# Paired score maxima, a split constant and a new order of steps in a four-layer attention and expert kernel

## What was changed

- A step s1 now covers two heads: TensorE fills two banks of VectorE's ring, and VectorE takes the maxima of both heads by one instruction over the two banks where they are neighbours in the ring; where the first is the ring's last bank, it takes two instructions. The four banks of VectorE are one tensor for that.
- The unrouted constant is computed in four steps of two experts, in banks of ScalarE's ring and with copies by ScalarE; the rest of the arithmetic moves to a step unrouted_c of VectorE. silu(b1) is made at the first expert instead of ahead of the constant.
- The last step y4 of batch 3 clears its bank with a product of zeros and adds the constant and the shared expert before it waits for GpSimd's sum of the experts; only the transposes of that sum come behind the wait.
- ORDER is new, with 51 fillers in place of 32.

```diff
-    "s1": (0, 1), "max1": (1, 0), ...
+    "s1": (0, 2), "max1": (1, 0), ...
-    "unrouted": (0, 1), "unrouted_t": (1, 0),
+    "unrouted": (1, 0), "unrouted_c": (0, 0), "unrouted_t": (1, 0),
...
 ORDER = """
-stat:0.0 xn:0.0 k:0.0 norm:0.0 q:0.0 v:0.0 stat:1.0 gates:0.0 k:1.0 xn:1.0 v:1.0+1 norm:1.0+2 plan_a:0.0 s1:0.0
-s1:0.1+1 s1:0.2 s1:0.3 q:1.0 s1:0.4 s1:0.5 plan_b:0.0 s1:0.6 s1:0.7 max1:0.0+1 stat:2.0 s1:1.0+3 stat:3.0 s1:1.1
-st1:0.0+1 plan_c:1.0 st1:0.1 s1:1.2 st1:0.2 st1:0.3 st1:0.4 s1:1.3 st1:0.5 s1:1.4+1 st1:0.6 s1:1.5 s1:1.6 s1:1.7
-st1:0.7 u:0.0 pv1:0.0 max1:1.0 pv1:0.1 heads1:0.0+1 k:2.0 plan_c:0.0+1 v:2.0+1 o1:0.0 st1:1.0 st1:1.1 xn:2.0
...
-shared:0.0 pv1:3.0 y2:1.0 gate_t:0.0 pv1:3.1 stat:1.2 wide:0.0 plan_c:2.0 heads1:3.0 wide:0.1 up:0.0 up:0.1
-unrouted:0.0 o1:3.0 up:0.2 wide:0.2 y1:3.0 qkv2:2.0 stat:3.1 xn:1.2 xn:3.1 down:0.0 down:0.1 down:0.2+1 norm:3.1
...
-down:2.5 gate_t:3.0 up:2.7 wide:3.0 down:2.6 wide:3.1 up:3.0 up:3.1 down:2.7 up:3.2 wide:3.2 down:3.0 down:3.1 up:3.3
-down:3.2 wide:3.3 up:3.4 up:3.5 down:3.3 down:3.4 up:3.6 up:3.7 down:3.5 down:3.6 down:3.7 y4:2.0+1 y4:3.0
+stat:0.0 xn:0.0 k:0.0 stat:1.0 norm:0.0+1 q:0.0+1 v:0.0 k:1.0 xn:1.0 v:1.0+3 norm:1.0+2 plan_a:0.0 s1:0.1+1 s1:0.3
+q:1.0 s1:0.5 plan_b:0.0 s1:0.7 gates:0.0 max1:0.0+1 stat:2.0 plan_c:1.0 stat:3.0 s1:1.1+3 st1:0.0+1 st1:0.1 st1:0.2
+st1:0.3 st1:0.4 s1:1.3 st1:0.5 st1:0.6 s1:1.5+1 s1:1.7 st1:0.7 u:0.0 pv1:0.0+1 max1:1.0 pv1:0.1 heads1:0.0+1 k:2.0
+v:2.0+1 plan_c:0.0+1 o1:0.0 st1:1.0 st1:1.1 xn:2.0 y1:0.0 depool:0.0 norm:2.0 st1:1.2 stat:0.1 st1:1.3 depool:1.0
...
+gate:0.0 shared:0.0 pv1:3.0 y2:1.0 gate_t:0.0 pv1:3.1 wide:0.0 stat:1.2 plan_c:2.0 heads1:3.0 xn:1.2 wide:0.1 up:0.0
+up:0.1+1 o1:3.0 unrouted:0.0 down:0.0 y1:3.0 qkv2:2.0 up:0.2 stat:3.1 xn:3.1 down:0.1 wide:0.2 norm:3.1 up:0.3
+norm:1.2 route:3.0 s2:2.0 s2:2.1 down:0.2+1 scale2:2.0 y3:1.0 up:0.4 unrouted:0.1 down:0.3 scale2:2.1 wide:0.3 up:0.5
+stat:1.3 scale2:2.2 unrouted:0.2 xn:1.3 pt2:2.0+1 up:0.6 pt2:2.1 unrouted:0.3 scale2:2.3 pt2:2.2 pt2:2.3 up:0.7
...
+wide:3.1 up:3.0 up:3.1 down:2.7 up:3.2 wide:3.2 down:3.0 up:3.3 down:3.1 down:3.2 wide:3.3 up:3.4 up:3.5 down:3.3
+down:3.4 up:3.6 up:3.7 down:3.5 down:3.6 y4:2.0 down:3.7 y4:3.0+1
 """
...
-        dve_banks = [stack.enter_context(nc.psum_tensor(f"dve_bank{i}", [P, 512], F32)) for i in range(DVE_RING)]
+        dve_psum = stack.enter_context(nc.psum_tensor("dve_banks", [P, DVE_RING, 512], F32))
...
@@ TensorE
                 elif what == "s1":
-                    j, pair = divmod(i, PAIRS)
-                    if i == 0:
+                    if i == 1:
...
-                    bank = take_dve(nd)
-                    lo, hi = 64 * j, 64 * j + ROW_MAX
-                    for t in range(TT):
-                        mm = pe.matmul(bank[:, t * T:(t + 1) * T], qstack[lo:hi, b % 2, pair, t * P:(t + 1) * P],
-                                       kstack[lo:hi, b % 2, pair, :], start=True, stop=True)
-                    mm.then_inc(dve_full, 1)
+                    for m, head in enumerate((i - 1, i)):
+                        j, pair = divmod(head, PAIRS)
+                        bank = take_dve(nd + m)
+                        lo, hi = 64 * j, 64 * j + ROW_MAX
+                        for t in range(TT):
+                            mm = pe.matmul(bank[:, t * T:(t + 1) * T], qstack[lo:hi, b % 2, pair, t * P:(t + 1) * P],
+                                           kstack[lo:hi, b % 2, pair, :], start=True, stop=True)
+                        mm.then_inc(dve_full, 1)
...
                 elif what == "unrouted":
-                    pe.wait_ge(silu_b1_done, 1)
-                    bank = take_dve(nd)
-                    for e in range(E):
+                    if i == 0:
+                        pe.wait_ge(silu_b1_done, 1)
+                    bank = take_act(na)
+                    for e in (2 * i, 2 * i + 1):
                         mm = pe.matmul(bank[:, e:e + 1], X("w2")[:, e * D:(e + 1) * D], silu_b1[:, e:e + 1],
                                        start=True, stop=True)
-                    mm.then_inc(dve_full, 1)
+                    mm.then_inc(act_full, 1)
...
+                    tail = b == B - 1
+                    if tail:
+                        pe.matmul(bank[:, 0:TT * D], gT[:, b, 0:P], zeros[:], start=True, stop=False)
+                    else:
+                        pe.wait_ge(prod_read, E * (b + 1))
...
+                    if tail:
+                        for t in range(TT):
+                            shared_part(t)
+                        pe.wait_ge(prod_read, E * (b + 1))
+                        for t in range(TT):
+                            mm = routed_part(t, t == TT - 1)
...
@@ ScalarE
+                    if k == 0:
+                        act.activation(silu_b1[:], X("b1"), ACT.Silu).then_inc(silu_b1_done, 1)
...
                 elif what == "unrouted":
-                    act.wait_ge(we_in, 16)
-                    act.activation(silu_b1[:], X("b1"), ACT.Silu).then_inc(silu_b1_done, 1)
+                    act.copy(unrouted_f[:, 2 * i:2 * i + 2], bank[:, 2 * i:2 * i + 2]).then_inc(act_done, 1)
...
@@ VectorE
                 elif what == "s1":
-                    dve.tensor_reduce(mx[:, b, :, i], bank[:].rearrange("p (t s) -> p t s", t=TT), AX.X, ALU.max
-                                      ).then_inc(dve_done, 1)
+                    if n % DVE_RING < DVE_RING - 1:
+                        dve.wait_ge(dve_full, n + 2)
+                        dve.tensor_reduce(mx[:, b, :, i - 1:i + 1].rearrange("p t h -> p h t"),
+                                          dve_psum[:, n % DVE_RING:n % DVE_RING + 2].rearrange("p h (t s) -> p h t s", t=TT),
+                                          AX.X, ALU.max).then_inc(dve_done, 2)
+                    else:
+                        for m in range(2):
+                            dve.wait_ge(dve_full, n + m + 1)
+                            dve.tensor_reduce(mx[:, b, :, i - 1 + m], dbank(n + m)[:].rearrange("p (t s) -> p t s", t=TT),
+                                              AX.X, ALU.max).then_inc(dve_done, 1)
...
@@ GpSimd, step gates
+                    link(pool.memset(zeros[:].bitcast(F32), 0.0))
```

More of the change, by code:

```diff
@@ L58 @@
     "stat": (0, 0), "xn": (0, 0), "norm": (1, 0),
-    "s1": (0, 1), "max1": (1, 0), "st1": (1, 0), "pv1": (1, 0), "heads1": (0, 1), "o1": (1, 0), "y1": (0, 1),
+    "s1": (0, 2), "max1": (1, 0), "st1": (1, 0), "pv1": (1, 0), "heads1": (0, 1), "o1": (1, 0), "y1": (0, 1),
     "route": (0, 1), "qkv2": (3, 0), "s2": (2, 0), "scale2": (0, 0), "pt2": (0, 1), "pv2": (1, 0), "y2": (0, 1),
@@ new lines @@
+st1:1.4 st1:1.5 norm:0.1 xn:0.1 st1:1.6 st1:1.7 consts:0.0 q:2.0 pv1:1.0 route:0.0 pv1:1.1+1 xn:3.0 v:3.0 heads1:1.0
+s1:2.1+3 o1:1.0 k:3.0 y1:1.0 s1:2.3 norm:3.0 q:3.0+3 stat:1.1 qkv2:0.0 xn:1.1 s1:2.5 s2:0.0 norm:1.1+3 s1:2.7
+depool:3.0 max1:2.0 s2:0.1 scale2:0.0 scale2:0.1 route:1.0 pt2:0.0+3 depool:2.0 st1:2.0 scale2:0.2 st1:2.1 pt2:0.1
+pt2:0.2+1 st1:2.2 scale2:0.3 st1:2.3 st1:2.4 pv2:0.0 s1:3.1 st1:2.5 pt2:0.3 st1:2.6+1 st1:2.7 pv1:2.0 pv1:2.1 pv2:0.1
+heads1:2.0 y2:0.0 o1:2.0 stat:0.2 s1:3.3 s1:3.5 qkv2:1.0 s1:3.7 xn:0.2 y1:2.0 norm:0.2 max1:3.0 s2:1.0 s2:1.1
@@ new lines @@
+scale2:1.0 scale2:1.1 st1:3.0 stat:2.1 pt2:1.0+3 scale2:1.2 y3:0.0 pt2:1.1 xn:2.1 st1:3.1+1 stat:0.3 st1:3.2 pv2:1.0
+norm:2.1 scale2:1.3 pt2:1.2 pt2:1.3 st1:3.3 st1:3.4 route:2.0 st1:3.5 st1:3.6 st1:3.7+1 xn:0.3 norm:0.3 pv2:1.1
+gate:0.0 shared:0.0 pv1:3.0 y2:1.0 gate_t:0.0 pv1:3.1 wide:0.0 stat:1.2 plan_c:2.0 heads1:3.0 xn:1.2 wide:0.1 up:0.0
+up:0.1+1 o1:3.0 unrouted:0.0 down:0.0 y1:3.0 qkv2:2.0 up:0.2 stat:3.1 xn:3.1 down:0.1 wide:0.2 norm:3.1 up:0.3
+norm:1.2 route:3.0 s2:2.0 s2:2.1 down:0.2+1 scale2:2.0 y3:1.0 up:0.4 unrouted:0.1 down:0.3 scale2:2.1 wide:0.3 up:0.5
@@ new lines @@
+stat:1.3 scale2:2.2 unrouted:0.2 xn:1.3 pt2:2.0+1 up:0.6 pt2:2.1 unrouted:0.3 scale2:2.3 pt2:2.2 pt2:2.3 up:0.7
+pv2:2.0 down:0.4 down:0.5 down:0.6 norm:1.3 pv2:2.1 gate:1.0 qkv2:3.0 unrouted_c:0.0 plan_c:3.0 down:0.7 y2:2.0
+unrouted_t:0.0+1 gate_t:1.0+1 stat:2.2 s2:3.0+1 s2:3.1 wide:1.0+1 wide:1.1 scale2:3.0 y4:0.0 up:1.0 xn:2.2 up:1.1
+norm:2.2 scale2:3.1 scale2:3.2 pt2:3.0+1 pt2:3.1 pt2:3.2+1 down:1.0 wide:1.2 scale2:3.3 down:1.1 up:1.2 y3:2.0
+stat:2.3 up:1.3 up:1.4 down:1.2 wide:1.3 pt2:3.3 pv2:3.0 norm:2.3 pv2:3.1 xn:2.3 gate:2.0 up:1.5+1 down:1.3 y2:3.0
@@ new lines @@
+stat:3.2 down:1.4 up:1.6 shared:1.0 gate_t:2.0 up:1.7 wide:2.0 down:1.5 wide:2.1 down:1.6 down:1.7 up:2.0 up:2.1+1
+norm:3.2 xn:3.2 down:2.0 wide:2.2 y4:1.0 y3:3.0 up:2.2 stat:3.3 down:2.1 up:2.3 up:2.4 norm:3.3 xn:3.3 wide:2.3 up:2.5
+down:2.2 gate:3.0 down:2.3 shared:2.0 down:2.4 up:2.6 shared:3.0+1 down:2.5 gate_t:3.0 up:2.7 wide:3.0 down:2.6
+wide:3.1 up:3.0 up:3.1 down:2.7 up:3.2 wide:3.2 down:3.0 up:3.3 down:3.1 down:3.2 wide:3.3 up:3.4 up:3.5 down:3.3
+down:3.4 up:3.6 up:3.7 down:3.5 down:3.6 y4:2.0 down:3.7 y4:3.0+1
@@ L215, in flamingo @@
```

(36 more changed lines are left out.)

## The program it belongs to

```python
x = x + tanh(g_xattn[0]) * cross_attention(ctx, layernorm(x))   # attention 1: 8 heads of 16, masked softmax
x = x + tanh(g_ffn[0])   * routed_attention(layernorm(x))       # 4 of 16 heads of 64, picked per batch
x = x + tanh(g_xattn[1]) * depool(layernorm(x), ctx, lens)      # scan with constant decay, gathered, plus a projection
x = x + tanh(g_ffn[1])   * experts(layernorm(x))                # 8 experts, 2 per token, plus a shared expert

# attention 1
scores = einsum('bthd,bshd->bhts', q, k) / sqrt(16)
scores = where(mask == 0, -inf, scores)
attn = softmax(scores, axis=-1)

# experts: for every expert e, with xs = token * routing weight
h  = silu(xs @ w1[e].T + b1[e]);  x2 = h @ w2[e].T + b2[e];  x3 = xs @ w3[e].T + b3[e]
y += sum(x2 * x3 * (idx == e))
z  = (silu(xt @ sw1.T) * (xt @ sw2.T)) @ sw3.T
```

## Baseline

| what | value |
|---|---|
| median of 3 runs (lowest to highest) | 223.34 us (223.33 to 226.06) |
| profiled execution, its own time | 222.16 us |
| span of its trace | 220.2 us |
| mean granted TensorE clock | 0.961 |
| TensorE busy | 194.0 us (88%) |
| VectorE busy | 151.0 us (69%) |
| ScalarE busy | 107.1 us (49%) |
| GpSimd busy | 60.7 us (28%) |

### One profiled run, no edit

One profiled execution on the slowest core, in us unless ns is written; L12 is line 12 of the kernel. 1 busy time (PEld: TensorE's weight loads), 2 busy tenths in 40 slices (PEclk: granted clock), 3 DMA queues, 4 the chain that ended last, 5 costly groups with the idle time before them and its releaser, 6 DMA issues.

```text
span 220.2 us, 3942 instructions
## 1 busy us (share of the span) xinstructions
PE 194.0 (88%) x1211; PEld 149.7 (68%) x1211; DVE 151.0 (69%) x471; ACT 107.1 (49%) x285; POOL 60.7 (28%) x101
## 2 busy tenths in 40 slices
PE   0769999688958989987898997999999999999994
PEld 0656666465746675866565884858888688788884
DVE  7488947396773883679857177767998586675541
ACT  2100019447104576347674247948574763595540
POOL 7167030424204000202202041221404063224451
PEclk9995569999999999999999699999999999999999
DMA  6964259122024020000011000200000000000001
GB/s 199 334 194 146 73 156 378 47 72 76 18 59 141 16 44 18 3 1 0 1 39 37 3 0 20 54 3 0 0 27 0 1 0 4 24 0 0 0 3 48
DMA packets 16631, 12.33 MB, mean 56 GB/s; under 512 B 8548, under 2 KB 15940, under 8 KB 16484
## 3 DMA queue, kind: packets, MB, share of 16 engines
q1 hardware_dynamic: 14476, 6.90, 11.1%
q10 hardware_dynamic: 2136, 5.19, 6.7%
HBM read 8.32 MB, written 0.52 MB: 40 GB/s over the span
## 4 chain that ended last, share of the span: by engine, by line
PE 61%; DVE 21%; issue 5%; SPq 3%; DMA 3%; ACT 3%; POOL 3%; ACTq 0%; DVEq 0%; POOLq 0%
PE dve_bank L709 5%; PE act_bank L692 5%; PE act_bank L693 5%; DVE nm L1005 4%; PE dve_bank L539 3%; DVE xn L921 3%; PE act_bank L639 3%; PE dve_bank L629 3%; PE act_bank L555 3%; PE act_bank L604 2%; PE act_bank L492 2%; PE act_bank L565 2%; PE dve_bank L459 2%; DMA cT<-ctx_features 2%; PE act_bank L620 2%
## 5 line engine op out<-in xcount | busy, mean ns | idle before, releaser
L1149 POOL TENSOR_TENSOR ctok<-ctok,cT 128x256 f32<-128x256 f32 x28 | 20.4, 730 | 40.9 <-DVE cT L1062 39.6
L979 DVE TENSOR_REDUCE mx<-dve_bank 128x2 f32<-128x512 f32 x32 | 20.7, 682 | 9.3 <-PE dve_bank L539 9.3
L828 ACT ACTIVATE hx<-act_bank,we 128x256 f32<-128x256 f32 x32 | 15.2, 475 | 23.6 <-PE act_bank L693 23.5
L1099 POOL TENSOR_SCALAR veps<-mv 128x2 f32<-128x2 f32 x16 | 3.1, 194 | 77.4 <-DVE mv L913 77.1
L779 ACT ACTIVATE pT<-act_bank 128x512 f32<-128x512 f32 x32 | 17.3, 600 | 10.1 <-PE act_bank L555 9.8
L692 PE MATMUL act_bank<-xw,we 128*128 128x256 f32 x64 | 19.8, 391 | 0.2 <-DVE xw L1055 0.2
L693 PE MATMUL act_bank<-xw,we 128*128 128x256 f32 x64 | 19.5, 387 | 0.0
L1062 DVE SCALAR_TENSOR_TENSOR cT<-dve_bank,we,hx 128x256 f32<-128x256 f32 x32 | 14.8, 479 | 6.3 <-PE dve_bank L709 6.2
L709 PE MATMUL dve_bank<-hx,we 128*128 128x256 f32 x64 | 18.2, 387 | 0.1
L808 ACT ACTIVATE p<-act_bank,nm 128x256 f32<-128x256 f32 x32 | 14.7, 484 | 4.9 <-DVE nm L1005 4.9
L829 ACT ACTIVATE hx<-act_bank,we 128x256 f32<-128x256 f32 x32 | 15.0, 470 | 0.0
(11 more groups left out here) (184 smaller groups left out, 443.4 us busy)
## 6 DMA issues: line engine op xcount, KB each, us to landing
we<-pack_e ACTq DMA_DIRECT2D x1, 1936.0 KB, 10.8
kstack<-parts SPq DMA_DIRECT2D x12, 128.0 KB, 2.1
qstack<-parts SPq DMA_DIRECT2D x12, 128.0 KB, 2.1
w2h<-head_weights SPq DMA_DIRECT2D x16, 96.0 KB, 2.3
cT<-ctx_features SPq DMA_DIRECT2D x4, 256.0 KB, 4.2
ctok<-ctx_tokens ACTq DMA_DIRECT2D x1, 1024.0 KB, 6.3
wb<-pack_b ACTq DMA_DIRECT2D x1, 594.5 KB, 7.3
xs<-x_tokens SPq DMA_DIRECT2D x4, 128.0 KB, 3.6
```

What stands on the lines that cost most here:

```text
L828: act.activation(hx[:, k % EXPERT_BUFS, 0, :], bank[:, 0:T], ACT.Silu, bias=X("b1")[:, i:i + 1])
L979: dve.tensor_reduce(mx[:, b, :, i], bank[:].rearrange("p (t s) -> p t s", t=TT), AX.X, ALU.max).then_inc(dve_done, 1)
L1149: ins = pool.tensor_tensor(yT[:, b % 2, :], yT[:, b % 2, :], prod[:, k % EXPERT_BUFS, :], ALU.add)
```

## Measured

The edit cost 2.3% of the run time.

| what | before | after |
|---|---|---|
| median | 223.67 us | 228.8 us (226.84 to 229.6, 4 runs) |
| ratio after to before | | 1.0228 (95% interval 1.0185 to 1.0271) |
| profiled execution, its own time | 222.16 us | 229.58 us |
| span of its trace | 220.2 us | 227.7 us |
| mean granted TensorE clock | 0.961 | 0.933 |

The kernel became slower by about 5 us. The profile shown is one of two executions of the changed kernel with a mean clock of 0.933 (229.6 us); the two others, at 0.968 and 0.970, took 228.0 and 226.8 us, and there is no trace of them. The profiled execution before is 1.5 us under the median of its kernel and the one after 0.8 us above, so the profiles differ by 7.4 us, 2.3 us more than the medians. The ratios leave out executions more than 1.5% above the fastest of their kernel, for instance five of the ten with the pairs alone.

A forecast was written before the change was run, and what follows sets the result against it. TensorE was taken to bound about 100 to 212 us, latency chains and VectorE sharing the path before. Terms -2.5 - 0.5 - 2.2 - 0.9 + 2.5 = -3.6 us gave 219.7 us, between 215.5 and 224.5 us.

The forecast's parts named there:

- The new order gives 2.5 us of early clock back: Start, about 16 to 33 us: GpSimd's constants and first value step behind batch 1's statistics, fillers in TensorE's waits; 2.5 us back.
- One instruction for two maxima saves 0.1 us: Maxima of two heads: one instruction saves perhaps 0.1 us in about twelve pairs, of which 0.5 us on the path.
- The unrouted constant in four places gives 2 to 2.5 us: Eight products, 2.18 us in one block, spread behind work already waiting, avoid slow expert products after them; 2 to 2.5 us back.
- The end gives 0.9 us: After the last down projection: batch 2's y4 moves ahead of it, batch 3's shared part under VectorE and GpSimd; about 0.9 us.
- 19 fillers cost 2.5 us on the path: 51 fillers for 32: at 0.43 us each they hold 8.2 us, 2.5 us of it on the path, the rest in waits.
- TensorE is busy without a gap, so each microsecond counts: From about 100 to 212 us TensorE is busy almost without a gap, so each microsecond of its work counts.
- The strongest way to the other side, 228 us: Early clock still falls, first filler waits for constants, most of 8.2 us of fillers hits saturated TensorE; about 228 us; slower 0.09.

## Afterwards

### Why the prediction was wrong

**The main cause.** The kernel got slower because the new order of the steps up to the routing of batch 0 makes the head products of batch 0 come late, the first work on the routed head weights, and little of that is regained behind. With the old order put back up to the routing, and all else of the change kept, the ratio to the kernel before was 0.9957 (0.9916 to 0.9998) instead of 1.0228. With only the first 28 us of the new order the ratio was 1.0159 (1.009 to 1.0228); with only the new order behind them, up to the routing, and the rest new, it was 1.0036 (0.9988 to 1.0084). By the middle values, measured from the kernel with the whole old start, the first 28 us add 2.0% and the remainder of the start 0.8%, which together is about the 2.7% between that kernel and the changed one. In the eleven profiles taken the head products end between 68.9 us (before) and 76.4 us (changed kernel), and from there to the last VectorE instruction it is 147.3 to 148.5 us in ten of them; only with the 19 additional fillers taken out is it 146.1 us.

**How it comes about.** The profile of the changed kernel shows VectorE's comparisons and a small step ahead of them 1.5 us slower beside GpSimd's memsets, a first maximum that waits for two heads (1.2 us instead of 0.7 us), and TensorE standing 4.3 us for a bank ahead of q of batch 1, where it stood 0.5 us before. The granted clock fell in that stand and was half from about 20 to 44 us, where it had been half from about 17 to 31 us before. The half speed moved from the scores for the maxima, where VectorE was busy without a gap, to the scores for the exponentials, which wait for TensorE: 2.0 us of delay at the maxima become 5.2 us at the end of the exponentials of batch 0. A second fall, from about 57.6 to 64.4 us, and a q step that now stands ahead of the routing bring it to 7.4 us at the routing. From there to the head products TensorE works without a wait longer than 0.20 us, with two groups of three fillers of 1.30 us each among its work.

The two executions of the changed kernel with a higher mean clock (0.968 and 0.970, above the 0.961 of the profile before) still took 228.0 and 226.8 us, so the longer half clock is not the whole loss. A kernel with only the first 28 us new shows another way at the same mean clock (0.970, 226.9 us): beside the kernel with the whole old start, which has the same instructions from the maxima on, 1.1 us at the maxima became 4.1 us at the end of the head products. The last transfer of the fetch took 3.48 us instead of 1.95 us, TensorE stood 2.72 us for it instead of 1.15 us, and eight records of the head products took 3.52 us instead of 1.99 us, at half the clock.

**What is not settled.** No one step of the first 28 us makes the loss. The pairs (one step for the maxima of two heads) undone in the changed kernel left a ratio of 1.0091, the 19 additional fillers taken out 1.0045, eight fillers put into the stand ahead of q of batch 1 1.0119, GpSimd's constants at their old place 1.0156. The pairs alone in the old order cost nothing that can be measured (0.9976, 0.9903 to 1.0049), and GpSimd's constants moved alone neither (1.0002, 0.9955 to 1.0049), though TensorE stood 3.65 us ahead of q of batch 1 there. Our reading is that the parts lose together, as each makes the same chain a little later and the half clock that follows decides what that is worth; no run shows this apart. Why the clock came back between 30 and 33 us in the other runs and at 44 us in the profile of the changed kernel stays open. So does why the last transfer of the head weights' fetch took 1.9 to 2.1 us in seven profiles and 3.2 to 3.5 us in three.

Point by point:

- *The new order gives 2.5 us of early clock back.* This step failed, and it decided the result. It counted the fillers that go into waits and did not follow the wait for the bank ahead of q of batch 1, where no filler of that step can run, because its fillers wait for the same bank. It also took GpSimd's constants as moved out of the way of the statistics, and not as moved beside VectorE's comparisons. Instead of 2.5 us gained, the order of the start cost 2.7%, 6 us, by the two ratios 0.9957 and 1.0228.
- *One instruction for two maxima saves 0.1 us.* The size was about right: 1.22 us against 1.28 us for two in a row. The 0.5 us on the path were not: the pairs alone made no difference that can be measured, and in the new order they cost about 1.4%.
- *The unrouted constant in four places gives 2 to 2.5 us.* The fall of the clock around 121 to 127 us is gone from the profile, and the size came out against it. From the first gate product of the experts to the last VectorE instruction it was 105.96 us before and 103.27 us in the changed kernel without its 19 additional fillers; 0.5 us of these 2.7 us belong to the end, so our estimate is 2.2 us for the constant and the new order there. The reason held less well: with the pairs alone, and the constant still one block, the clock did not fall there either and the stretch took 104.32 us. So about 1.6 us of the gain hang on a fall that the block does not always bring.
- *The end gives 0.9 us.* From ScalarE's last activation of the last expert to the last VectorE instruction it is 4.6 us (220.30 to 224.90 us) against 5.1 us (212.30 to 217.37 us). The mechanism held: the sum of the experts waits under the shared part. About half of the size came.
- *19 fillers cost 2.5 us on the path.* Their removal gave 4 us, so the term was too small, but not by much. The step "TensorE is busy without a gap, so each microsecond counts" held behind the first gate product: five fillers fewer (2.2 us at 0.43 us each) gave 1.8 us there. Between the routing and that product nine fewer gave nothing, as TensorE then stood for the fetch of the head weights; the remainder came ahead of the routing.
- *The strongest way to the other side, 228 us.* The time was met, the way only in part, so luck has a share in it. The early clock fell all the same, and the first filler waited for its constants (0.18 us) and ran 1.2 us at half clock. Of the 8.2 us of fillers about 1.8 us landed on the saturated part, not most; the larger loss came from the order of the start.

On the collision of the two engines the Trainium skill, page "SBUF — State Buffer", section "Who interferes with whom", says that VectorE in a mode that uses two ports and GpSimd exclude each other for a whole instruction, that the one that issues first keeps the ports, and that tensor_reduce on trn2 never contends. The trace agrees in what it shows: GpSimd's memset began at 17.03 us, VectorE's tensor_scalar of eight elements at 17.14 us took 0.87 us instead of 0.17 us and ended with it, while the maxima that ran beside GpSimd's tensor_scalar instructions (21.5 to 22.1 us) took 1.2 us as elsewhere.

### What to carry to other kernels

Look for the step whose result much of the later work waits for (here the routing, with a fetch behind it), and judge a new order by when the first work on that result comes. Count added work by stretches: where the engine works nearly without a gap it may cost most of its time (here 1.8 of 2.2 us), and where the engine would wait it may cost nothing. Ahead of every wait that a new order makes longer, ask what the clock will be behind it and whether the work there is the one that sets the pace. A delay that costs nothing alone may cost with the next one: undo the parts one at a time, and all of them together, before a part is blamed.

### What was not expected of the hardware

- An instruction of VectorE on eight elements took 0.87 us beside a GpSimd memset that began 0.1 us earlier, five times its usual 0.17 us.
- Fillers cost by where they stand: five taken out behind the first gate product, 2.2 us of work, gave 1.8 us; nine taken out ahead of it made TensorE stand 2.98 us for a transfer, and the clock fell behind that.
- With the same steps in the same order from the first gate product on, the clock fell at 121 to 127 us in the profile before and not with the pairs alone: 105.96 us for 104.32 us.
- Two kernels with the same instructions in the same order from 28 us on, 1.1 us apart there, were 4.1 us apart at the end.
- The mean clock of one and the same kernel was 0.933 in two executions and 0.968 to 0.970 in two others. The Trainium skill, page "TensorE: Matmul & The Clock Gate", Part 1, says that the number of matmuls at the slow clock varies from run to run of one kernel; the mean clocks here agree with that.
